# Partner features of a rotary embedding: moved on chip by transfers in place of products with exchanged weights

**Profiler page.** How to read it: one execution, slowest core, us unless ns; L and a number is a source line. 1 busy time by engine, 2 the same in 40 slices (tenths; PEclk the granted TensorE clock), 3 DMA queues, 4 the chain that set the end, 5 groups by cost and what they waited for, 6 DMA issues and landing times.

```text
span 2738.6 us, 46677 instructions
## 1 busy us (share of the span) xinstructions
PE 2351.6 (86%) x16808; PEld 1412.6 (52%) x16808; DVE 1790.5 (65%) x4837; ACT 1769.1 (65%) x3549; POOL 722.0 (26%) x731
## 2 busy tenths in 40 slices
PE   2588988888988889889898898988988988988987
PEld 1244555455554556446555455555555555544654
DVE  3476576755867558766577666675586755865484
ACT  3376657755677557766477665775657765775664
POOL 2000263012620226102350035400262013610362
PEclk9589989988999999989898999998999989999999
DMA  4863302433043330433205321153403443042000
GB/s 162 331 204 149 148 35 99 152 154 154 5 143 128 159 134 33 158 139 135 101 32 190 150 111 81 67 184 135 174 5 113 138 173 139 1 170 78 1 5 5
DMA packets 101045, 319.98 MB, mean 117 GB/s; under 512 B 6984, under 2 KB 16848, under 8 KB 84176
## 3 DMA queue, kind: packets, MB, share of 16 engines
q1 hardware_dynamic: 100816, 317.01, 30.7%
HBM read 147.12 MB, written 169.87 MB: 116 GB/s over the span
## 4 chain that ended last, share of the span: by engine, by line
PE 60%; ACT 16%; DVE 12%; issue 7%; DMA 0%; POOL 0%; DVEq 0%; ACTq 0%
PE ps L1373 6%; PE ps L1458 6%; PE ps L1548 5%; PE ps L1460 5%; PE ps L1459 5%; PE ps L1498 5%; PE ps L1536 4%; PE ps L1386 4%; ACT v L787 3%; DVE ps L1019 3%; PE ps L511 2%; PE ps L506 2%; PE ps L461 2%; ACT pt L940 2%; PE ps L1359 2%
## 5 line engine op out<-in xcount | busy, mean ns | idle before, releaser
L787 ACT ACTIVATE v<-ps,mx 128x512 f32<-128x512 f32 x416 | 277.3, 691 | 92.4 <-DVE mx L1019 91.5
L1373 PE MATMUL ps<-k_ident,v 128*128 128x128 f32 x1664 | 253.1, 300 | 40.9 <-ACT v L787 16.1
L1373 PEld LDWEIGHTS ps<-k_ident,v 128*128 128x128 f32 x1664 | 201.1, 152 | 154.5 <-ACT v L787 56.5
L859 ACT ACTIVATE pt<-pt,mn 128x128 f32<-128x128 f32 (+3 forms) x512 | 279.7, 551 | 0.0
L744 POOL TENSOR_TENSOR pt<-pt 128x512 f16<-128x512 f32 x128 | 150.2, 1173 | 490.4 <-ACT pt L940 490.1
L1132 DVE CUSTOM_DVE_ANT_0 pt<-ps,k_mask_s 128x128 f32<-128x128 f32 (+3 forms) x512 | 236.9, 483 | 47.8 <-PE ps L1498 38.9
L1019 DVE CUSTOM_DVE_ANT_0 ps<-ps,work 128x512 f32<-128x512 f32 x352 | 235.0, 712 | 34.2 <-PE ps L1359 34.1
L723 POOL TENSOR_TENSOR work<-work 128x512 f32<-128x512 f32 x128 | 162.7, 1271 | 308.1 <-DVE work L1122 236.4
L1536 PE MATMUL ps<-k_ident,pt 128*128 128x128 f32 x1280 | 214.3, 283 | 31.4 <-ACT ext L873 31.4
L506 PE MATMUL ps<-pz,qv 32*128 32x128 f16 (+2 forms) x768 | 201.0, 297 | 35.2 <-DVE ext L529 10.2
L717 POOL TENSOR_SCALAR pt<-pt,inv 128x128 f32<-128x128 f32 (+1 forms) x256 | 198.0, 785 | 120.7 <-DVE inv L1141 120.0
(11 more groups left out here) (230 smaller groups left out, 5691.9 us busy)
## 6 DMA issues: line engine op xcount, KB each, us to landing
work<-spill SPq DMA_DIRECT2D x88, 1024.0 KB, 5.1
spill<-ext SPq DMA_DIRECT2D x64, 1280.0 KB, 4.5
spill<-v SPq DMA_DIRECT2D x32, 1280.0 KB, 4.5
spill<-work SPq DMA_DIRECT2D x32, 1280.0 KB, 4.6
ext<-spill SPq DMA_DIRECT2D x40, 1024.0 KB, 5.0
pt<-in_m_w SPq DMA_DIRECT2D x2, 2048.0 KB, 13.9
xin<-in_x SPq DMA_DIRECT2D x8, 256.0 KB, 2.7
out<-xo SPq DMA_DIRECT2D x8, 256.0 KB, 2.2
```

What stands on the lines that cost most here:

```text
L787: act.activation(score_rows(h)[:, i, :], bank((i + 2) % 4), ACT.Exp, bias=mx[:, h % 2, i, 0:1], scale=-1.0).then_inc(sem["a_exp_act"], 1)
L859: act.activation(p_, p_, ACT.Exp, bias=mn[:, h % 4, i:i + 1], scale=-1.0, accum_out=total[:, h % 4, i:i + 1]).then_inc(sem["c_exp_act"], 1)
L1373: last = pe.transpose(bank(4 + j % 2)[:, blk(i)], score_rows(h)[:, i, blk(j)], ident[:])
```

**Starting point.**

| what | value |
|---|---|
| median of three executions | 2743.4 us |
| the profiled execution, its time | 2740.55 us |
| the profiled execution, its span | 2738.6 us |
| mean granted clock of TensorE | 0.916 |
| busy TensorE / VectorE / ScalarE / GpSimd | 86% / 65% / 65% / 26% of the span |
| GpSimd sum of the rotation (L723), 128 x 512 | 1271 ns, x128 |
| ScalarE rounding (L852), 128 x 512 | 626 ns, x128 |
| GpSimd remainder (L728), 128 x 512 | 1152 to 1272 ns, x128 |
| store of one batch's result, 256 KB | 2.2 us from issue to landing, x8 |
| share of TensorE in the chain that ended last | 60% |

**Reference program.**

```python
def apply_rope(x):
    ...
    x1, x2 = (x[..., 0::2], x[..., 1::2])
    rot = jnp.stack([x1 * cos - x2 * sin, x1 * sin + x2 * cos], axis=-1)
    return rot.reshape(x.shape)
...
q = split_heads(x @ Wq)
k = split_heads(x @ Wk)
v = split_heads(x @ Wv)
q = apply_rope(q)
k = apply_rope(k)
sim = jnp.einsum('bid,bjd->bij', q, k) * scale
...
attn = jax.nn.softmax(sim, axis=-1)
out = jnp.einsum('bij,bjd->bid', attn, v)
...
return out @ Wo + bo
```

**Modification.** The exchanged weights, their loads and their products go. TensorE projects all 512 tokens of an `r` at once with the plain weights; VectorE multiplies the bank twice, by a sine table and by a cosine table; two transfers from SBUF to SBUF, issued by SyncE, copy the even partitions of the sine product to the odd ones of a second tile `twin` and the other way round; GpSimd adds the cosine product and `twin`. TensorE and VectorE work seven steps ahead, GpSimd and ScalarE six as before. In TensorE's order the values' products now stand before the third transpose. Its core:

```diff
-SPLIT = ("c_wq", "c_wqs", "c_wk", "c_wks", "c_wv", "m_w1", "m_w2")
+SPLIT = ("c_wq", "c_wk", "c_wv", "m_w1", "m_w2")
...
+        twin = work[:, S:3 * S].rearrange("p (a s) -> p a s", s=S)
         a32 = work[:, 3 * S:5 * S].rearrange("p (a s) -> p a s", s=S)
-        ta = work[:, 5 * S:9 * S].rearrange("p (r f t s) -> p r f t s", r=2, f=2, t=2)
+        ta = work[:, 5 * S:9 * S].rearrange("p (r t s) -> p r t s", r=2, t=2)
...
+        def c_swap(sp, b, r):
+
+            if r >= 2:
+                sp.wait_ge(*after(b, "c_sum_pool", r - 2))
+            sp.wait_ge(*after(b, "c_turn_dve", 2 * r))
+            for odd in range(2):
+                sp.dma_start(twin[odd:P:2, r % 2, :], ta[1 - odd:P:2, r % 2, 0, :]).then_inc(swapped[r % 2], 16)
...
+                    for r in range(CH):
+                        c_swap(sp, b, r)
...
                     pool.wait_ge(*after(b, "c_turn_dve", 2 * r + 1))
+                    pool.wait_ge(swapped[r % 2], 32 * (CH // 2 * b + r // 2 + 1))
                     if r >= 2:
                         pool.wait_ge(*after(b, "c_lo_pool", r - 2))
-                    pool.tensor_tensor(a32[:, r % 2, :].rearrange("p (f s) -> p f s", f=2), ta[:, r % 2, :, 0, :],
-                                       ta[:, r % 2, :, 1, :], ALU.add).then_inc(sem["c_sum_pool"], 1)
+                    pool.tensor_tensor(a32[:, r % 2, :], ta[:, r % 2, 1, :], twin[:, r % 2, :], ALU.add).then_inc(sem["c_sum_pool"], 1)
...
-                def c_turn(r, f):
-                    if r == 0 and f == 0 and b + 1 < B:
+                def c_turn(r, t):
+                    if r == 0 and t == 0 and b + 1 < B:
                         dve.wait_ge(written[3], WRITES * b + 16 * SLOT.count(3))
-                    dve.wait_ge(*after(b, "c_w_pe", 2 * r + f))
+                    dve.wait_ge(*after(b, "c_w_pe", r))
                     if r >= 2:
                         dve.wait_ge(*after(b, "c_sum_pool", r - 2))
-                    src = bank(4).rearrange("p (t s) -> p t s", t=2)
                     if r % 2:
-                        dve.tensor_tensor(ta[:, r % 2, f, :, :], src, k["c_turn"][:, f, :, :], ALU.mult
+                        dve.tensor_tensor(ta[:, r % 2, t, :], bank(4), k["c_turn"][:, t, :], ALU.mult
                                           ).then_inc(sem["c_turn_dve"], 1)
                     else:
-                        dve.scalar_tensor_tensor(out=ta[:, r % 2, f, :, :], in0=src, scalar=-C_SCALE, in1=k["c_turn"][:, f, :, :],
+                        dve.scalar_tensor_tensor(out=ta[:, r % 2, t, :], in0=bank(4), scalar=-C_SCALE, in1=k["c_turn"][:, t, :],
                                                  op0=ALU.mult, op1=ALU.mult).then_inc(sem["c_turn_dve"], 1)
...
-                    for s_ in range(-6, CH + 1):
-                        r, h, t = s_ + 6, s_ + 2, s_ - 1
+                    for s_ in range(-7, CH + 1):
+                        r, h, t = s_ + 7, s_ + 2, s_ - 1
...
-                def c_w(r, f):
-
-                    if r or f:
-                        pe.wait_ge(*after(b, "c_turn_dve", 2 * r + f - 1))
-                    for t, w in enumerate((("c_wq", "c_wqs"), ("c_wk", "c_wks"))[r % 2]):
-                        last = three(bank(4)[:, half_of(t)], half_pair(w, blk(r // 2)), (xh[:, half_of(f)], xl[:, half_of(f)]))
+                def c_w(r):
+
+                    if r:
+                        pe.wait_ge(*after(b, "c_turn_dve", 2 * r - 1))
+                    last = three(bank(4), half_pair(("c_wq", "c_wk")[r % 2], blk(r // 2)), (xh, xl))
                     last.then_inc(sem["c_w_pe"], 1)
...
-                    for s_ in range(-6, CH + 4):
-                        r, t = s_ + 6, s_ - 1
+                    for s_ in range(-7, CH + 4):
+                        r, t = s_ + 7, s_ - 1
                         c, u = (s_ - 3) // 2, 2 * ((s_ - 3) % 2)
                         if -1 <= s_ + 2 < CH:
                             c_score(s_ + 2)
                         if r < CH:
-                            c_w(r, 0)
+                            c_w(r)
                         if -5 < s_ < 0:
                             c_v(2 * s_ + 8)
                         if 0 <= t < CH:
                             c_transpose(t, 0)
+                        if 0 <= t < CH:
                             c_transpose(t, 1)
-                        if r < CH:
-                            c_w(r, 1)
                         if -5 < s_ < 0:
                             c_v(2 * s_ + 9)
+                        if 0 <= c < NC_:
+                            c_values(c, u)
+                        if 0 <= c < NC_:
+                            c_values(c, u + 1)
                         if 0 <= t < CH:
                             c_transpose(t, 2)
-                        if 0 <= c < NC_:
-                            c_values(c, u)
-                            c_values(c, u + 1)
                         if 0 <= t < CH:
                             c_transpose(t, 3)
                         if s_ >= 5 and s_ % 2:
...
-    c["c_turn"] = turn_table(np.cos(ang), np.where(fc % 2 == 0, -1.0, 1.0)[:, None] * np.sin(ang))
+    c["c_turn"] = np.stack([np.where(fc % 2 == 0, 1.0, -1.0)[:, None] * np.sin(ang), np.cos(ang)], 1).astype(np.float32)
```

More of the change, by code:

```diff
@@ L185 @@
     "m_lo_dve": 16, "m_lo_pool": 16, "xh_act": 2, "xl_dve": 2, "m_down_pe": 8, "m_x_dve": 32, "c_v_pe": 8, "c_v_act": 4,
-    "c_v_dve": 4, "c_xb_dve": 1, "c_w_pe": 32, "c_turn_dve": 32, "c_sum_pool": 16, "c_hi_act": 16, "c_lo_pool": 16,
+    "c_v_dve": 4, "c_xb_dve": 1, "c_w_pe": 16, "c_turn_dve": 32, "c_sum_pool": 16, "c_hi_act": 16, "c_lo_pool": 16,
     "c_s_pe": 64, "c_min_dve": 64, "c_exp_act": 64, "c_inv_dve": 16, "c_scale_pool": 32, "c_scale_act": 16,
@@ L210, in build @@
         sem = {name: ctx.enter_context(nc.semaphore(name)) for name in SIGNALS}
+        swapped = tuple(ctx.enter_context(nc.semaphore("c_swapped_%d" % u)) for u in range(2))
         x_loaded = ctx.enter_context(nc.semaphore("x_loaded"))
@@ L345, in build @@
         eflat = ext[:].rearrange("p u m -> p (u m)")
-        staged = {"c_wq": eflat[:, 0:CH * CDH], "c_wqs": eflat[:, CH * CDH:2 * CH * CDH],
-                  "c_wk": q32[:, 0:2, :].rearrange("p a s -> p (a s)"), "c_wks": ta[:, 1, :, :, :].rearrange("p f t s -> p (f t s)"),
+        staged = {"c_wq": eflat[:, 0:CH * CDH], "c_wk": q32[:, 0:2, :].rearrange("p a s -> p (a s)"),
                   "c_wv": v[:, 0, :],
                   "m_w1": flat[:, 0:E * F], "m_w2": flat[:, E * F:2 * E * F]}
-        loaded = {name: (narrow_loaded, 16 * 5) for name in staged}
+        loaded = {name: (narrow_loaded, 16 * 3) for name in staged}
         loaded["m_w1"], loaded["m_w2"] = (up_loaded, 16), (down_loaded, 16)
@@ L1732, in split16 @@
     return hi, (t - hi.astype(np.float64)).astype(np.float16)
-def turn_table(cos, sin):
-    return np.stack([cos.reshape(P, 2, HS), sin.reshape(P, 2, HS)], 2).astype(np.float32)
 def constants():
@@ L1783, in rows @@
         return np.broadcast_to(vec.reshape(1, D), (P, D))
-    def swap(w):
-        return np.flip(w.reshape(w.shape[0], -1, 2), 2).reshape(w.shape)
     a = {}
@@ L1807, in layout @@
     a["c_wq"], a["c_wk"], a["c_wv"] = v["L1_attn_Wq"], v["L1_attn_Wk"], v["L1_attn_Wv"]
-    a["c_wqs"], a["c_wks"] = swap(v["L1_attn_Wq"]), swap(v["L1_attn_Wk"])
     a["c_wo"] = v["L1_attn_Wo"].reshape(NC_, P, D).transpose(1, 0, 2)
```

**Estimate beforehand.** It took TensorE to bound the last attention's later stretch and VectorE the one before; 3.5 + 1 - 1 gave 3.5 us a batch, 28 in eight, plus 1 or 2 at the start: about 2714, predicted 2716 us (2698 to 2738).

**After the run.** Run time went down by 1.3%.

The changed kernel takes 2706.9 us (median of four executions, 2704.4 to 2709.9) against 2744.1 us before: a ratio of 0.9867 with a 95% interval of 0.985 to 0.9884, or 37 us less. The profiled execution has a span of 2705.9 us, 32.7 us under that of before, and a mean granted clock of 0.896, lower than the 0.916 of before. TensorE has two levels, 1.2 and 2.4 GHz, so a mean of 0.896 means that 2 x (1 - 0.896) x 2705.9 = 563 us were spent at 1.2 GHz, where the kernel before spent 460 us.

A forecast was written before the change was run, and what follows sets the result against it.

The forecast's parts named there:

- The shed columns: Last attention's head steps bound by TensorE: each sheds about 0.64 us of products, gaining 0.5 us for about seven steps, 3.5 us a batch.
- a last step without VectorE's products: Last step with rotary products: its two VectorE products (0.69 us each) move into the opening, about 1 us more gain.
- they could fall to 5.13 us: Head steps of the last attention, 5.77 us each, could lose the shed 0.64 us and take 5.13 us.
- The opening: Start of each batch's attention: VectorE, idle 5.5 of 15.9 us, takes in the moved products; first sum about 1 us later.
- the landing of the first transfer: Each batch's first sum: 2.9 us estimated from sine product to sum, about 1 us delay; later transfers hidden.
- VectorE's floor: Head steps: VectorE's own work of 4.88 us a step lies just below 5.13 us; handshakes with TensorE keep part of the idle time.
- The start: Start of the kernel: two loads and four conversions vanish, 1 or 2 us less.
- The other side: Openings paced by transfers landing at 5 us or more; sixteen sums some 0.5 us later each, about 2755 us; slower 0.09.

**Why the forecast of 2716 us held, and what in it did not.**

The forecast was 2716 us, some 27 us less than before (its sum gave 29); measured were 37 us less. Direction and range held. The main cause, though, was only half seen, and the number owes something to luck: terms that the forecast did not have, or had with the wrong sign, came to some 36 us of gain (the opening, heads 10 to 15, the end) and 34 us of loss (heads 0 to 4, the time between the batches), and nearly cancelled. The figures below are sums over the eight batches. The attention of a batch is cut into its opening (from VectorE's first rotary product to its reciprocal for head 0), heads 0 to 4, 4 to 10 and 10 to 15 (from reciprocal to reciprocal), and its end (to the last output projection).

**The shed columns, right in size, wrong in condition.** The forecast said that the steps bound by TensorE shed 0.64 us of products each, and gain about 0.5 us of it. In heads 4 to 10 they took 246.4 us instead of 270.4, which is 0.5 us a step; that is 3.0 us a batch, where the forecast had 3.5 us for seven steps and 1 us for a last step without VectorE's products. But it counted this gain as following from the halved products alone and gave the moved values' products no term. With the values' products put back in their old place and everything else of the change kept, the kernel took 2746.7 us, no less than before; with every projection computed twice and the new order kept, 2744.8 us; with the new order alone in the old kernel, 2731.4 us. So the main cause of the 37 us is the two together: half the projection products, and the values' products put into the gap that the other half left. There TensorE must wait for ScalarE to copy the first transpose before it can write the third. In the old order this wait was 32.2 us in heads 4 to 10 as soon as the second half of the projection was gone; before the change, and with the whole change, it was nothing there. The step that failed is "they could fall to 5.13 us": it subtracted the removed work from a full engine without asking what the removed work had covered.

**Steps without projections: left out.** The forecast gave them nothing. Heads 10 to 15 and the end gained 9.6 and 11.5 us; the new order alone gave 9.6 and 5.8 us of that. The rest of the end's gain goes with less time at 1.2 GHz there (17 us, against 38 us with the new order alone), which no run tests.

**The opening: mis-sized, with the wrong sign.** The forecast charged each batch 1 us for the landing of the first transfer. The opening got 15.3 us shorter, 1.9 us a batch. Two exchanges of the single bank between TensorE and VectorE per projection became one, and a shorter one; doubling the opening's products alone put it back to 194.7 us, against 194.9 us before the change. The landing was sized well: 1.3 us a batch less without the transfers. In the median, though, taking the transfers out changed nothing (2707.0 us).

**Heads 0 to 4: left out.** They took 17.5 us more than before the change, which is more than the opening had gained. VectorE's scaling of the probabilities isn't of fixed length: it took 1.08 us in the mean beside GpSimd's remainder and 0.42 us beside GpSimd's scaling or none. The kernel before has this meeting too, but in heads 0 to 4 it grew: 0.72 us a scaling before, 1.17 us after, 14 us over the 32 scalings. Moving the scaling up in VectorE's order took 22.3 us out of this stretch. Besides, TensorE waits 3.1 us once a batch for GpSimd's remainder before the scores, 24.6 us in all and nothing before the change. It does so without the transfers and with the scaling moved up as well, and no run shows what it costs.

That the long scalings are those beside GpSimd's remainder is the trace's. The Trainium skill, in "SBUF — State Buffer", section "Who interferes with whom", gives as the reason a pair of ports shared by VectorE and GpSimd: an instruction like this scaling can take it in one of VectorE's fast modes, GpSimd's instructions use it, and whoever comes first has it for the whole instruction. The trace agrees for GpSimd's remainder, which has two inputs: the long scalings end 0.21 to 0.22 us after it does. It disagrees for GpSimd's own scaling, which has one: beside it 40 of 40 scalings of VectorE took no longer than beside an idle GpSimd.

**VectorE's floor: not what bounds the later steps.** The forecast took VectorE's work as 4.88 us a step from the mean of a long stretch, called it "just below" the new 5.13 us, and took its handshakes with TensorE for the rest. In heads 4 to 10 the step became 5.13 us (30.8 us for six). With the scaling moved up each scaling there took 0.57 us instead of 0.90 us, and the stretch got only 1.6 us shorter: VectorE's work was not the bound. TensorE's remaining waits there are 21.3 us, 15.7 us of them for ScalarE's copy of a finished pair of heads, which the forecast did not have; whether this copy is the bound stays open.

**The clock: no term.** The time between the batches, which the change doesn't touch, grew from 1381.9 to 1398.0 us; TensorE is at 1.2 GHz for 294 us of it instead of 266, and for 563 us of the whole changed kernel instead of 460. The forecast took the clock as unchanged. In the 48 stretches between the first seven batches, in the profiles of all eight kernels, 1 us more at 1.2 GHz goes with 0.28 us more of time (correlation 0.91). By that the clock would account for about 8 of the 16 us, an estimate; the other half, and why the clock is lower there, stay open: the two kernels' instructions are the same between the batches but for the first projection, and no run held the clock fixed. In the opening the fall of the clock follows TensorE's work: it fell to 0.85 in the mean, and with twice the products in it stayed at 1.00.

**The start: small, right in sign.** The first product of the program starts at 33.12 instead of 36.58 us, and two weights fewer are loaded ahead of it; the forecast had 1 to 2 us for the start, and the time up to the first rotary product fell by 5.0 us.

**The other side.** The forecast named late transfers as the way to a slower kernel. They landed after 2.0 us (at most 4.1 us) and cost nothing in the median. Its price for that case doesn't add up either: sixteen sums 0.5 us later each, in eight batches, are 64 us, and 2714 + 64 is 2778 us and not 2755. The real way to no gain was the order of TensorE's work, and the forecast did not name it.

**What to carry to other kernels.**

When work is taken off an in-order engine, look at what it stood between: if the next instruction waits for another engine, the removed work was covering that wait, and the gain appears only when other ready work takes its place. Here the halved projections alone gave nothing, the new order alone 13 us, and both 37 us. When a bound moves from one engine to the next, take the second engine's step from its instructions one by one and look at the spread of each: an instruction whose longest case is three times its shortest collides with something, and its place in the order may be worth as much as the change at hand (here 22 us in the stretch where one line was moved, and 45 us in the whole kernel, the rest where nothing was edited).

**What the runs showed of the hardware.**

- VectorE's `TENSOR_SCALAR` on 128x384 in 32 bits, in place in SBUF, took 0.42 us alone or beside GpSimd's `TENSOR_SCALAR`, and up to 1.54 us (the slowest of 128) beside GpSimd's `TENSOR_TENSOR` of 128x512. The 80 longer than 0.45 us in the changed kernel all ended 0.21 to 0.22 us after the end of such a `TENSOR_TENSOR`.
- Transfers of 128 KB from SBUF to SBUF, every second partition to its neighbour, landed 2.0 us after issue in the median (1.9 to 4.1 us).
- In the opening of the second batch TensorE waited 1.46, 1.38 and 1.75 us between projections of three products, and its clock went to 1.2 GHz: products of 512 columns followed each other by 0.40 to 0.43 us instead of 0.22 us. With six products a projection between waits of 1.46, 1.38 and 1.39 us it stayed at 2.4 GHz. The start and the length of the products show the fall:

```profile
672.37 0.39 PE L1468 MATMUL ps<-qhi,s_c_wq 128*128 128x512 f16 x1 [1.38 <-DVE work L1129]
672.59 0.38 PE L1469 MATMUL ps<-qhi,s_c_wq 128*128 128x512 f16 x1
...
674.93 0.61 PE L1468 MATMUL ps<-qhi,s_c_wk 128*128 128x512 f16 x1 [1.75 <-DVE work L1132]
675.33 0.63 PE L1469 MATMUL ps<-qhi,s_c_wk 128*128 128x512 f16 x1
675.76 0.63 PE L1470 MATMUL ps<-qhi,s_c_wk 128*128 128x512 f16 x1
```

- Time at 1.2 GHz changed far from the edit: between the batches, with the same instructions, it was 266 us before, 294 us in the changed kernel and 218 us with the scaling moved up, and that part took 1382, 1398 and 1376 us.
